# Linear attention and the second router as one stage

### What does this kernel compute?

```python
x = x + attn_a(layernorm(x))      # causal softmax attention, 16 heads of 64
x = x + ffn(layernorm(x))         # first expert block
x = x + attn_b(layernorm(x))      # linear attention, 16 heads of 8
x = x + ffn(layernorm(x))         # second expert block, the same weights
return x
...
def attn_b(x):                    # x: B, N, C
    q, k, v = split(x @ w_qkv.T)
    q, k = relu(q), relu(k)
    z = 1.0 / (einsum('bhd,bhdn->bhn', k.sum(axis=-1), q) + eps)
    context = einsum('bhdn,bhen->bhde', v, k)
    out = einsum('bhde,bhen->bhdn', context, q) * z[:, :, None, :]
    return out.transpose(0, 3, 1, 2).reshape(B, N, C) @ w_proj.T + b_proj
...
def ffn(x):                       # x: 4096, 128; E = 64 experts, K = 6, CAP = 48
    scores = sigmoid(x @ router_weight.T)
    _, top_idx = top_k(scores + expert_bias, K)
    probs = top_scores / (sum(top_scores) + 1e-20)
    # each expert takes the first CAP tokens, over all batches, that chose it
    ...
    y = einsum('ecf,efh->ech', gelu(einsum('ech,ehf->ecf', xs, w1)), w2)
    shared = gelu(x @ sw1.T) @ sw2.T
    return scatter_add(y * probs) + shared
```

### What does the change do?

The layer norm and the second router are taken out as stages and put into `attention_b`. Batch b is worked on by the attention while batch b-1 is normed again, scored and marked, and batch b-2 has its tokens picked. Each batch has lists of its own: `keys` is 512 wide on two partition halves, and eight lists of 48 are merged once at the end, from a tile of 384. The shared expert's products come after the last batch of attention, with the last of their eight groups behind the slot products. The copies of `v` go from VectorE to ScalarE, GpSimd norms batches 2 and 3 for the attention, and the last replacement of a pick or merge is left out. The diff, cut to its core:

```diff
     def dve_pick(self, dve, r):
         found = self.first[:, r * 8:(r + 1) * 8]
         self.link(dve, self.nc.vector.max(found, self.keys[:, :]))
-        self.link(dve, self.nc.vector.match_replace(self.keys[:, :], found, self.keys[:, :], -1.0))
+        if r < CAP // 8 - 1:
+            self.link(dve, self.nc.vector.match_replace(self.keys[:, :], found, self.keys[:, :], -1.0))
 
     def dve_lists(self, dve):
         self.link(dve, self.nc.vector.tensor_copy(self.both[:, CAP:2 * CAP], self.first[0:E, :]))
         self.link(dve, self.nc.vector.tensor_copy(self.both[:, 2 * CAP:], self.first[E:, :]))
 
+    def dve_keep_lists(self, dve, b):
+        at = 2 * b * CAP
+        self.link(dve, self.nc.vector.tensor_copy(self.both[:, at:at + CAP], self.first[0:E, :]))
+        self.link(dve, self.nc.vector.tensor_copy(self.both[:, at + CAP:at + 2 * CAP], self.first[E:, :]))
+
     def dve_merge(self, dve, r):
         found = self.placed[:, P + r * 8:P + (r + 1) * 8]
         self.link(dve, self.nc.vector.max(found, self.both[:, :]))
-        self.link(dve, self.nc.vector.match_replace(self.both[:, :], found, self.both[:, :], -1.0))
+        if r < CAP // 8 - 1:
+            self.link(dve, self.nc.vector.match_replace(self.both[:, :], found, self.both[:, :], -1.0))
...
-        attention_b(nc, X, mean_var, rstd, shift, ident, wqB_in, wkvB_in, wpB_in, bpB_in, headmask_in)
+        attention_b(nc, X, XT, mean_var, rstd, shift, ident, wqB_in, wkvB_in, wpB_in, bpB_in, headmask_in,
+                    rw_in, eb_in, sw1_in, sw2_in, keyrow_in, table, slots)
         if stop == "b":
             return store(nc, X, out, sem)
-        experts(nc, X, XT, mean_var, rstd, shift, ident, rw_in, eb_in, w1_in, w2_in, w1, w2, keylow, sw1_in, sw2_in,
-                keyrow_in, table, slots, out)
+        routed(nc, X, ident, w1, w2, keylow, table, *slots, mean_var, rstd, shift, out, "f1")
...
-def experts(nc, X, XT, mean_var, rstd, shift, ident, rw_in, eb_in, w1_in, w2_in, w1, w2, keylow, sw1_in, sw2_in,
-            keyrow_in, table, slots, out):
-    layernorm(nc, X, mean_var, rstd, shift, "f1")
-    router(nc, X, XT, rstd, shift, ident, rw_in, eb_in, sw1_in, sw2_in, keyrow_in, table,
-           w1_in, w2_in, w1, w2, keylow, *slots, False, "f1")
-    routed(nc, X, ident, w1, w2, keylow, table, *slots, mean_var, rstd, shift, out, "f1")
-
-
-def router(nc, X, XT, rstd, shift, ident, rw_in, eb_in, sw1_in, sw2_in, keyrow_in, table,
-           w1_in, w2_in, w1, w2, keylow, gather_idx, slot_key, slot_mask, load_experts, tag):
...
+        hidden = sb("hidden", [P, 2, 2, GC])
+        shared_out = sb("shared_out", [P, 2, GC])
+        pj = pb("pj", [P, 2, GC])
+        op = pb("op", [P, 2, 2, 2 * C])
         tp = pb("tp", [P, GC])
-        pj = [pb(f"pj{u}", [P, GC]) for u in range(2)]
         kvp = pb("kvp", [P, GC])
-        op = [pb(f"op{u}", [P, 2, 2 * C]) for u in range(2)]
-        to = pb("to", [P, GC])
+        rt = pb("rt", [P, GC])
         yo = pb("yo", [P, GC])
+        TURN = [rt[:, :], yo[:, :]]
+        WIDE = [pj[:, :, :], op[:, :, :, :].rearrange("p u k c -> p u (k c)")]
+        SUMS = [tp, kvp]
...
+            for b in range(B):
+                route.sp_store_x(sp, b)
+                route.sp_store_w(sp, b)
+            sp.wait_ge(route.xn_stored, 16 * B)
+            sp.wait_ge(route.w_stored, 16 * B)
...
+            def add_bias(b):
...
+            def normalise(b):
+                pool.wait_ge(turned, 2 * (b - 1))
+                for k in range(BT):
+                    t = b * BT + k
+                    nc.gpsimd.tensor_scalar(xn[:, b % 2, k, :], X[:, t, :], rstd[:, t:t + 1], shift[:, t:t + 1],
+                                            ALU.mult, ALU.add).then_inc(normed, 1)
+
+            for u in range(2):
+                nc.gpsimd.memset(vv[:, u, :, C:], 1.0).then_inc(ones_set, 1)
+            route.pool_clear(pool)
+            pool.wait_ge(loaded, 80)
+            for b in range(B):
+                add_bias(b)
+                if b == 1:
+                    normalise(2)
+                if b == 2:
+                    route.pool_normalise(pool, 0)
+                    normalise(3)
+            pool.wait_ge(biased, B)
+            for b in range(1, B):
+                route.pool_chosen(pool, b - 1)
+                route.pool_weights(pool, b - 1)
+                route.pool_normalise(pool, b)
+            route.pool_chosen(pool, B - 1)
+            route.pool_weights(pool, B - 1)
+            for q in range(NG):
+                xs = X[:, q * GT:(q + 1) * GT, :]
+                pool.wait_ge(s_copied, q + 1)
+                nc.gpsimd.tensor_tensor(xs, xs, shared_out[:, q % 2, :].rearrange("p (t c) -> p t c", t=GT), ALU.add)\
+                    .then_inc(s_joined, 1)
...
+            def turn_x(r):
+                if r:
+                    pe.wait_ge(route.keys_ready, r)
+                pe.wait_ge(y_added, 2 * (r + 1))
+                route.pe_turn_x(pe, r, TURN)
+
+            def turn_mask(r):
+                pe.wait_ge(route.scored, r + 1)
+                route.pe_turn_mask(pe, r, rt[:, :])
+
+            def shared_first(q):
+                if q >= 2:
+                    pe.wait_ge(sh_gelu, q - 1)
+                for c in range(2):
+                    last = nc.tensor.matmul(WIDE[q % 2][:, c, :], sw1[:, c * P:(c + 1) * P],
+                                            XT[:, q * GC:(q + 1) * GC], start=True, stop=True)
+                last.then_inc(sh_ready, 1)
+
+            def shared_second(q):
+                pe.wait_ge(sh_gelu, q + 1)
+                if q >= 2:
+                    pe.wait_ge(s_copied, q - 1)
+                for k in range(GT):
+                    for c in range(2):
+                        last = nc.tensor.matmul(SUMS[q % 2][:, k * P:(k + 1) * P], hidden[:, q % 2, c, k * P:(k + 1) * P],
+                                                sw2[:, c, :], start=(c == 0), stop=(c == 1))
+                last.then_inc(s_ready, 1)
+
+            pe.wait_ge(loaded, 80)
+            turn_in(0)
+            for n in range(6):
+                project(0, n)
+            pe.wait_ge(ones_set, 2)
+            sum_kv(0)
+            pe.wait_ge(route_loaded, 16 * 6)
+            for b in range(B):
+                more = b + 1 < B
+                outputs(b, 0)
+                outputs(b, 1)
+                if b:
+                    turn_x(b - 1)
+                if more:
+                    turn_in(b + 1)
+                    project(b + 1, 0)
+                    project(b + 1, 1)
+                outputs(b, 2)
+                outputs(b, 3)
+                if more:
+                    for n in range(2, 6):
+                        project(b + 1, n)
+                turn_o(b)
+                if more:
+                    sum_kv(b + 1)
+                project_out(b)
+                if b:
+                    route.pe_logits(pe, b - 1, rt[:, :])
+                    turn_mask(b - 1)
+            pe.wait_ge(pj_read, 6 * B)
+            pe.wait_ge(o_ready, 4 * B)
+            shared_first(0)
+            shared_first(1)
+            pe.wait_ge(o_copied, 2 * B)
+            shared_second(0)
+            shared_first(2)
+            turn_x(B - 1)
+            pe.wait_ge(kstep, 3 * B)
+            shared_second(1)
+            route.pe_logits(pe, B - 1, rt[:, :])
+            shared_first(3)
+            shared_second(2)
+            turn_mask(B - 1)
+            for q in range(3, NG):
+                if q == NG - 1:
+                    pe.wait_ge(route.xt_copied, 2 * B)
+                    route.pe_slots(pe, yo[:, :])
+                if q + 1 < NG:
+                    shared_first(q + 1)
+                shared_second(q)
...
+            def copy_kv(b, n):
+                act.wait_ge(pj_ready, 6 * b + n + 1)
+                if n == 0 and b >= 2:
+                    act.wait_ge(kv_ready, b - 1)
+                halves = pj[:, n % 2, :].rearrange("p (k s c) -> p k s c", k=2, s=2)
+                nc.scalar.activation(vv[:, b % 2, 2 * n:2 * n + 2, 0:C], halves[:, :, 1, :], ACT.Copy)
...
+            act.wait_ge(ones_set, 2)
+            copy_in(0)
+            for n in range(4):
+                copy_kv(0, n)
+            copy_q(0, 0)
+            copy_q(0, 1)
             for b in range(B):
-                if b + 1 < B:
-                    copy_projections(b + 1)
+                more = b + 1 < B
+                if b:
+                    route.act_copy_x(act, b - 1, TURN)
+                if more:
+                    copy_in(b + 1)
+                    for n in range(4):
+                        copy_kv(b + 1, n)
+                    copy_q(b + 1, 0)
+                    copy_q(b + 1, 1)
                 for h in range(2):
                     act.wait_ge(o_turned, 2 * b + h + 1)
-                    nc.scalar.activation(oT[:, h * GC:(h + 1) * GC], to[:, :], ACT.Copy).then_inc(o_copied, 1)
```

(272 more changed lines are left out.)

292 lines of the change are left out of this document (3 added, 289 removed).

### What does the profiler show before the change?

One profiled execution on the slowest core, in us unless ns is written; L12 is line 12 of the kernel. 1 busy time (PEld: TensorE's weight loads), 2 busy tenths in 40 slices (PEclk: granted clock), 3 DMA queues, 4 the chain that ended last, 5 costly groups with the idle time before them and its releaser, 6 DMA issues. The chain is left out here.

```text
span 1759.2 us, 33752 instructions
## 1 busy us (share of the span) xinstructions
PE 1597.9 (91%) x12444; PEld 1235.9 (70%) x12444; DVE 1178.0 (67%) x2419; ACT 901.2 (51%) x1943; POOL 635.3 (36%) x381
## 2 busy tenths in 40 slices
PE   4799999999999999999999999999978997658799
PEld 2577777777777777777777777777656775446677
DVE  4466776667667766766776776677554685568567
ACT  2566666666666666666666666666431202123110
POOL 0633444334444333544433454433046002042700
PEclk8799999999999999999999999999997998958899
DMA  3000000000000000000000000000402000030201
GB/s 88 5 6 6 6 6 10 6 6 6 18 6 6 17 6 6 6 18 6 10 12 6 6 6 18 10 6 12 115 24 54 1 1 10 1 98 6 54 6 44
DMA packets 49533, 32.22 MB, mean 18 GB/s; under 512 B 11616, under 2 KB 48224, under 8 KB 49120
## 3 DMA queue, kind: packets, MB, share of 16 engines
q1 hardware_dynamic: 47072, 25.37, 5.4%
q0 software_dynamic: 2304, 4.72, 1.1%
HBM read 21.69 MB, written 8.39 MB: 17 GB/s over the span
## 5 line engine op out<-in xcount | busy, mean ns | idle before, releaser
L945 ACT ACTIVATE probs<-S,negmax 128x640 f32<-128x640 f32 (+7 forms) x512 | 379.6, 741 | 362.7 <-DVE negmax L1120 358.9
L1120 DVE TENSOR_REDUCE negmax<-S 128x1 f32<-128x640 f32 (+7 forms) x512 | 385.8, 754 | 250.3 <-PE S L707 229.8
L704 PE MATMUL S<-wide 128*128 128x512 f32 (+3 forms) x1536 | 401.2, 370 | 19.1 <-POOL wide L1188 14.2
L724 PE MATMUL TP<-ident,probs 128*128 128x128 f32 x2304 | 352.9, 280 | 16.1 <-ACT PT L912 12.6
L724 PEld LDWEIGHTS TP<-ident,probs 128*128 128x128 f32 x2304 | 253.5, 141 | 157.9 <-issue 94.3
L1188 POOL TENSOR_TENSOR wide<-KT,wide 64x1024 fp32r<-64x1024 f32 x128 | 311.7, 2435 | 104.1 <-ACT wide L895 89.3
L737 PE MATMUL O<-PT,V 128*64 128x128 f32 x4608 | 307.9, 278 | 0.0
L704 PEld LDWEIGHTS S<-wide 128*128 128x128 f32 x1536 | 253.6, 192 | 49.7 <-issue 25.6
L1051 DVE COPY PT<-TP 128x512 f32<-128x512 f32 (+3 forms) x384 | 201.5, 552 | 126.9 <-PE TP L724 124.8
L1181 POOL TENSOR_TENSOR wide<-QT,wide 64x1024 fp32r<-64x1024 f32 x64 | 151.8, 2372 | 353.0 <-ACT wide L895 324.8
L737 PEld LDWEIGHTS O<-PT,V 128*64 128x64 f32 x4608 | 246.3, 137 | 20.2 <-issue 5.4
(11 more groups left out here) (239 smaller groups left out, 1948.1 us busy)
## 6 DMA issues: line engine op xcount, KB each, us to landing
wqk<-wqk_in SPq DMA_DIRECT2D x34, 128.0 KB, 2.1
table<-xn_f SPq DMA_DIRECT2D x8, 512.0 KB, 3.4
w<-w_in SPq DMA_DIRECT2D x8, 512.0 KB, 8.6
wu<-wu_in SPq DMA_DIRECT2D x33, 64.0 KB, 2.0
X<-x_in SPq DMA_DIRECT2D x4, 512.0 KB, 6.0
table<-weights_f SPq DMA_DIRECT2D x8, 256.0 KB, 2.7
out<-X SPq DMA_DIRECT2D x8, 256.0 KB, 2.3
keylow<-keyrow_in SPq DMA_DIRECT2D x2, 512.0 KB, 6.2
```

Of the source, the lines that this page charges most:

```text
L704: nc.tensor.matmul(S[h][:, a * P:b * P], Q2[:, u, h, i * P:(i + 1) * P], part[:, u, h, a * P:b * P], start=part is KH, stop=part is KL and ...
L724: last = nc.tensor.transpose(TP[n % 2][:, (k - a) * P:(k - a + 1) * P], probs[:, h, pi % 2, k * P:(k + 1) * P], ident[:, :])
L945: nc.scalar.activation(probs[:, h, i % 2, 0:w], S[h][:, 0:w], ACT.Exp, bias=negmax[:, i % 2, h:h + 1], accum_out=rowsum[:, u, i, h:h + 1]) ...
L1120: nc.vector.tensor_reduce(out=negmax[:, i % 2, h:h + 1], in_=S[h][:, 0:(i + 1) * P], op=ALU.max, axis=AX.X, negate=True).then_inc(max_read ...
```

### How long did it take before?

| | |
|---|---|
| median of three runs | 1760.09 us (1759.76 to 1763.28) |
| the profiled execution | 1761.38 us, span 1759.2 us |
| TensorE, VectorE busy over the span | 91%, 67% |
| ScalarE, GpSimd busy over the span | 51%, 36% |
| `attention_b`: first statement on VectorE to the last add to X | 1453.42 to 1532.10 us |
| layer norm, then `router` on VectorE | 1532.42 us, 1543.40 us |
| the chain of waits that ends last: its first piece, the start of the second `routed` | 1626.43 us |
| VectorE on one batch's four divisions in `attention_b` | 1495.61 to 1499.65 us |
| first to last marking step of a batch in `router` | 1554.50 to 1558.89 us |
| a load of ScalarE's function table | 1.28 us |
| the wait for the slot products, end of the merge to first slot step | 4.58 us |

### Did it help?

Slower: a run takes 0.54% more time than it did.

The changed kernel takes 1769.71 us (1768.7 to 1770.98, five runs) against 1760.09 us before (1756.65 to 1763.28, five runs): a ratio of 1.0054, 95% interval 1.0038 to 1.007. It is slower by 9.6 us. The spans of the two profiled executions, 1767.8 and 1759.2 us, are 8.6 us apart.

What follows compares the result with a forecast made beforehand. It took the serial norm, marking and picking before the second gather as the bound; longer iterations, a tail of about 50 us, 3 us of shared group and clock losses gave about 1632 against 1626 us, so 1765 us, range 1747 to 1782.

Steps and rivals of the forecast that it cites:

- The balance of the stretch: Last attention add to slot keys: 94 us of serial norm, marking and picking, against picks and a chain only partly hidden.
- the forecast side: Whole kernel: slower than before, chance 0.49, against 0.36 for faster and 0.15 for within 0.2%.
- The chain in the iteration: Attention iterations: router steps from projection out to GpSimd norms hold back next projections; some 30, 30 and 27 us.
- The picks of batches 0 and 1: Picks at 512 keys, 8.3 us a batch: only those of these two batches hide behind attention.
- The table loads: Score inside each attention iteration: two loads of 1.28 us each lie in the chain.
- The norm on GpSimd: Chain inside each attention iteration: eight GpSimd norms of 0.52 us, 4.1 us.
- The clock: Attention iterations: the clock falls in the new gaps, costing some 2 us in each of three.
- The tail: Batch 3's norm, score, marks, picks, merge and slots: about 50 us, ending near 1625 us; last shared group adds 3 us.
- The way to the other side: Attention iterations: weights, norm and turn hide under divisions and picks, clock full, 25 us each, 1748 us; faster had chance 0.36.

### Why was the prediction right, and where its terms were off?

**The main cause.** The change was slower by 9.6 us because TensorE's program turned (transposed) the router's normed copy of batch b-1 ahead of the attention's own projections of batch b+1. An engine's program runs in order. So the projections, and in the last iteration the remaining outputs, had to wait until GpSimd had normed batch b-1, for which the weights, the total and the marks had to be done from batch 2's iteration on. The three iterations took 26.0, 34.1 and 29.0 us instead of 17.8, 17.8 and 8.4. With only that turn moved behind the projections they took 20.4, 27.6 and 25.2 us, and the kernel 1751.8 us, against 1769.7 us for the change as made and 1760.1 us before. The loss turns into a gain of about 9 us. The turn is 16.0 of the 45.1 us by which the iterations grew; the other 29 us remain with the late turn, and the 36.2 us saved behind the last add to X more than pay for them.

The Trainium skill ("PSUM — Partial Sum Buffer", Engine vs sequencer instructions) says that the queues of ScalarE, VectorE and GpSimd are strictly first in, first out, and that matmuls start and complete in program order. The trace agrees: TensorE stood 2.60 us before the turn at 1525.28 us while projections that needed nothing of it were behind it.

**The balance of the stretch: right, with a slip in the sum.** The prediction set a serial stretch of norm, marks and picks against picks and a chain that only partly hide, and came out 5 us slower at 1765 us; measured 1769.7 us, on the forecast side and inside the range of 1747 to 1782 us. Its own terms (an end near 1625 us, 3 us for the shared group, 2 us in each of three iterations) make 1634 us and not the 1632 it wrote, so some 1768 us in all. It also read 17.8 us for each attention iteration of the kernel before, where the last took 8.4; that figure isn't a term of its sum. From the last add to X to the first gather the time fell from 95.2 to 59.0 us, and up to that add it rose from 78.7 to 122.3 us.

**The chain in the iteration: the decisive term, right as a mechanism and in its sum, but not in its split.** The router's chain inside each iteration, with TensorE holding back the next projections behind the turn, was put at 30, 30 and 27 us, 87 in all, with 2 us more for each by the clock. Measured were 89.1 us, spread differently. Batch 1's iteration is shorter (26.0), as no marks stand in it yet (VectorE is busy 8.65 us in it, against 18.89 and 22.17 in the next two). Batch 2's is longer (34.1): marks, norm and the projections of batch 3 all stand in it. Batch 3's (29.0) has three late picks more in its chain, but no projections. That the sum came within 4 us is in part luck, since two loads that cost nothing, 7.7 us over the three, were in it (below).

**The picks of batches 0 and 1: hidden only in part.** The prediction let all of them hide. But three of batch 0's stood between the marks and the total of batch 1, and with the total taken ahead of two of them batch 3's iteration took 26.4 us instead of 29.0, and the kernel 1766.4 us.

**The table loads: wrong.** Two loads of 1.28 us were put on the chain of each iteration. Both are in the changed kernel's trace, the first ahead of the logits and the second behind the score:

```profile
1507.14 1.28 ACT L204 ACT_TABLE_LOAD   x1
1513.01 0.60 ACT L204 ACTIVATE scores_f_b<-rt_b 128x512 f32<-128x512 f32 x1 [4.59 <-PE rt_b L195]
1513.63 1.28 ACT L153 ACT_TABLE_LOAD   x1
1514.92 0.21 ACT L153 ACTIVATE rstd<-rstd 128x8 f32<-128x8 f32 x1
```

The first load is over 4.59 us before the score can start, the root is done at 1515.13 us and VectorE wants it at 1518.52 us. So it is in the other iteration with a score too, and neither load costs anything there; batch 1's has neither a score nor a load in its chain. The Trainium skill ("ScalarE: Activation LUTs", What ACT_TABLE_LOAD costs) puts a load at about 1283 ns and adds a drain of about 1380 ns. The load agrees; here the root starts 0.01 us after the load's end, so that no drain shows behind it.

**The norm on GpSimd: oversized.** Eight tiles were put at 4.1 us from the old router's 517 ns a tile; in the new stage a tile takes 453 ns, eight 3.5 us.

**The clock: right in kind and near in size.** A lower granted clock in the gaps was put at 2 us an iteration. The iterations had 0.80, 0.75 and 0.70 where attention alone had had 1.00, and with the turn moved back they had 0.92, 0.88 and 0.79. TensorE's busy time over nearly the same instructions fell by 2.1, 3.5 and 0.7 us with it, 6.3 of the 16.0 us; that the clock alone made these wasn't shown, and the two together aren't separated further. Not in the sum was the slower start of the stage behind, 1.9 us.

**The tail: right in sum, and one wait missed.** It was put at 50 us and 3 us for the last shared group, from the marks of batch 2, which were seen ending near 1575 us and ended at 1582.8 us. It took 46.5 us to the slot keys and then 3.9 us until the stage was over. Unforeseen was that GpSimd adds no shared group until the weights of batch 3 are done: ScalarE stands 11.7 us before its third copy, and the groups reach up to the slot products. With the adds taken earlier and the slot products last the kernel took 1765.5 us, still above the kernel before, so this is the lesser loss: 2.8 us by stretches.

**The way to the other side: the one that the runs showed.** The prediction named iterations of 25 us in which weights, norm and turn hide, and 1748 us. The late turn alone gave 20.4, 27.6 and 25.2 us and 1751.8 us. That the order of TensorE's program decides between the two ways was not in it.

**What the runs leave open.** With the late turn the iterations still take 24.4 us in the mean, against 14.7 before (17.8, 17.8 and 8.4). What sets them now was not shown; in the second and third TensorE waits 6.69 us for VectorE's marks. Moving the turn of the marks back as well brought nothing (1754.7 us), since TensorE then waited 3.5 and 5.7 us for divisions behind the marks in VectorE's program. That is read from its trace; an order with the divisions first wasn't run.

### What carries over to other kernels?

Running one chain beside another on engines that execute in order gives overlap only if, in every engine's program, what doesn't depend on the slow chain stands ahead of what does: the same instructions with one turn moved differed by 18 us in the median and by 16 us in the three iterations. So when two stages are merged, walk TensorE's program and ask at each wait what ready work stands behind it. And price a wait by what it holds up: the earlier total brought 2 to 3 us while TensorE waited on the norm, and nothing once it didn't.

### What did the runs show of the hardware?

- The 20 small slot products took 4.43 us in the kernel before and 4.41 us in the run that put them last, behind an idle TensorE. Right behind shared products they took 2.40 us in the changed kernel. The granted clock over them was 0.50, 0.50 and 1.00, so 1.2 GHz twice and 2.4 GHz in the changed kernel; TensorE had been idle for 2.87 us, 4.92 us and not at all before them. The Trainium skill ("TensorE: Matmul & The Clock Gate", The HAM clock gate) tells of these two levels, and that TensorE's own activity releases the higher one; the trace agrees. With the adds taken earlier and the slot products last the tail became 2.8 us shorter; had the slot products stayed at 2.40 us it would have been 4.8 (an estimate, from 4.41 less 2.40).
- The code ahead of the edited stage, the same in the changed kernel and its edits, reached it at 1447.07 to 1454.64 us in the profiled executions. These 7.6 us are nearly as much as the runs of one kernel scatter (1747.7 to 1756.2 us with the late turn), and so lengths of stretches are the better measure of differences of 3 us.
- GpSimd's norm of one tile took 453 ns in the merged stage and 517 ns in the old router. The cause stays open.
